# Three attention loops in one kernel: the place of the transposes of attended rows, and of the second reduction of maxima

## What was changed

In the unmasked attentions TensorE's `turn_attended` of item n - 3 is issued ahead of `maxima` of item n + 1 and no longer behind it. In the masked attention VectorE issues both reductions of item n + 1 at the head of its step, then `normalise`, `add_output` and `restate`, where `restate` is now of the item whose output has just been added, and no longer of the one before. The rest is as it was.

```diff
--- before.py
+++ after.py
@@ -974,11 +974,13 @@
             for n in range(B + 4):
                 if 2 <= n < B + 2:
                     weigh_values(n - 2)
+                if not windowed and 3 <= n < B + 3:
+                    turn_attended(n - 3)
                 if n + 1 < B:
                     maxima(n + 1)
                 if n == 1:
                     hold_clock(pe, env, ps[:, 7, 0:P], 4)
-                if 3 <= n < B + 3:
+                if windowed and 3 <= n < B + 3:
                     turn_attended(n - 3)
                 if 2 <= n < B + 2:
                     turn_sums(n - 2)
@@ -1230,14 +1232,18 @@
             for n in range(B + 5):
                 if n + 1 < B:
                     maxima(n + 1, 0)
-                if n >= 5:
+                    if windowed:
+                        maxima(n + 1, 1)
+                if n >= 5 and not windowed:
                     restate(n - 5)
                 if 2 <= n < B + 2:
                     normalise(n - 2)
-                if n + 1 < B:
+                if n + 1 < B and not windowed:
                     maxima(n + 1, 1)
                 if 4 <= n < B + 4:
                     add_output(n - 4)
+                    if windowed:
+                        restate(n - 4)
                 if n == AHEAD + 4:
                     normal_ahead(dve, t, env, 1, restated, AHEAD, rows_only=windowed)
 
```

## The computation

```python
# B=16 items, S=128 rows, 16 heads of 16
q, k, v = heads(layernorm(x) @ Wq.T + bq), heads(ctx @ Wk.T + bk), heads(ctx @ Wv.T + bv)
scores = einsum('bhqd,bhkd->bhqk', q, k) / sqrt(16)
# attention 1 only: scores = where(abs(i - j) <= 64, scores, -inf)
out = softmax(scores, axis=-1) @ v
x = x + merge(out) @ Wo.T + bo
```

## Where the time went without the edit

| what | value |
|---|---|
| measured, median of 3 | 1991.34 us |
| profiled execution | 1996.39 us |
| its span | 1994.7 us |
| busy over the span: PE, DVE, ACT, POOL | 90%, 75%, 58%, 23% |
| reductions of the maxima (L1162, 96 times) | 116.4 us busy, 1220 ns each, 42.1 us idle before them |
| 360 to 455 us (attention 1): PE, DVE, ACT, POOL busy | 78.3, 73.4, 59.2, 53.9 us; granted clock 1.00 |
| 1385 to 1465 us (attention 2) | 71.5, 61.3, 59.8, 30.4 us; granted clock 1.00 |
| 1580 to 1655 us (attention 3) | 66.0, 58.7, 53.2, 25.2 us; granted clock 0.98 |

### Profiler output for the unedited kernel

One profiled execution on the slowest core, in us unless ns is written; L12 is line 12 of the kernel. 1 busy time (PEld: TensorE's weight loads), 2 busy tenths in 40 slices (PEclk: granted clock), 3 DMA queues, 4 the chain that ended last, 5 costly groups with the idle time before them and its releaser, 6 DMA issues. The chain is left out here.

```text
span 1994.7 us, 41448 instructions
## 1 busy us (share of the span) xinstructions
PE 1787.3 (90%) x16120; PEld 1319.5 (66%) x16120; DVE 1499.5 (75%) x3084; ACT 1161.6 (58%) x1946; POOL 456.9 (23%) x525
## 2 busy tenths in 40 slices
PE   7959888886799999999999999997888897799997
PEld 6944456565366666666666666765766476688886
DVE  6987887787778777777777777677866786688885
ACT  3534884665455566666666666554752573477774
POOL 0000401361035422222100000001310330255664
PEclk9979999998899999999999999998989897899999
DMA  6120321002122222222100000004000302688885
GB/s 220 45 93 11 111 101 54 2 3 97 43 96 96 83 75 78 83 75 78 51 22 22 22 1 1 1 1 162 3 23 26 138 3 84 204 255 241 241 253 110
DMA packets 102401, 164.84 MB, mean 83 GB/s; under 512 B 14912, under 2 KB 75392, under 8 KB 101024
## 3 DMA queue, kind: packets, MB, share of 16 engines
q1 hardware_dynamic: 85696, 124.52, 18.8%
q0 software_dynamic: 16512, 37.68, 6.5%
HBM read 126.24 MB, written 38.03 MB: 82 GB/s over the span
## 5 line engine op out<-in xcount | busy, mean ns | idle before, releaser
L2831 PE MATMUL sl_ps_eo<-sl_w,sl_hT 128*128 128x256 f16 x3072 | 353.0, 273 | 0.8 <-DVE sl_hT L3125 0.7
L2808 PE MATMUL sl_ps_h<-sl_slot_inT,sl_w 128*128 128x512 f16 x1536 | 339.3, 379 | 5.5 <-ACT sl_h L2951 5.5
L2831 PEld LDWEIGHTS sl_ps_eo<-sl_w,sl_hT 128*128 128x128 f16 x3072 | 298.5, 98 | 35.8 <-DVE sl_hT L3125 1.3
L2951 ACT ACTIVATE sl_h<-sl_ps_h,sl_b1T 128x512 f32<-128x512 f32 x256 | 175.7, 687 | 175.4 <-PE sl_ps_h L2808 158.5
L2808 PEld LDWEIGHTS sl_ps_h<-sl_slot_inT,sl_w 128*128 128x128 f16 x1536 | 149.6, 98 | 182.6 <-ACT sl_h L2951 9.5
L3125 DVE TENSOR_TENSOR sl_hT<-sl_h,sl_hT 128x512 f16<-128x512 f32 x256 | 184.5, 723 | 90.3 <-ACT sl_hT L2954 85.8
L1162 DVE TENSOR_REDUCE at_neg_max<-at_ps 128x8 bf16<-128x1024 f32 x96 | 116.4, 1220 | 42.1 <-PE at_ps L863 42.1
L2328 PE MATMUL mo_ps_h<-mo_xgT,mo_w 128*128 128x256 f16 x1104 | 127.5, 277 | 5.8 <-issue 4.6
L3139 DVE SCALAR_TENSOR_TENSOR sl_result<-sl_ps_eo,sl_b 128x256 f32<-128x256 f32 x128 | 54.3, 424 | 94.3 <-PE sl_ps_eo L2831 90.7
L2339 PE MATMUL mo_ps_eo<-mo_w,mo_hT 128*128 128x256 f16 x1104 | 124.3, 273 | 0.6 <-DVE mo_y L2580 0.6
L2328 PEld LDWEIGHTS mo_ps_h<-mo_xgT,mo_w 128*128 128x128 f16 x1104 | 108.8, 99 | 21.9 <-issue 7.7
(11 more groups left out here) (485 smaller groups left out, 3870.0 us busy)
## 6 DMA issues: line engine op xcount, KB each, us to landing
mo_w_raw<-in_L_ffn_W SPq DMA_DIRECT2D x46, 1024.0 KB, 7.9
sl_w_in<-in_L_ffn_w SPq DMA_DIRECT2D x16, 1024.0 KB, 5.4
value_rows<-sl_xn POOLq DMA_DIRECT2D x32, 256.0 KB, 2.3
at_v<-value_rows SPq DMA_DIRECT2D x8, 1024.0 KB, 12.5
sl_xn<-keys POOLq DMA_DIRECT2D x16, 256.0 KB, 2.9
sl_xn<-values POOLq DMA_DIRECT2D x32, 128.0 KB, 2.5
mo_b<-in_L_ffn_b SPq DMA_DIRECT2D x23, 128.0 KB, 5.1
keys<-qf_w_inT SPq DMA_DIRECT2D x10, 256.0 KB, 2.2
```

What stands on the lines that cost most here:

```text
L2808: last = pe.matmul(ps_h[:, j % 2], w1[:, e % 2, w, k, j * P:(j + 1) * P], slot_inT[:, q % 2, x, k].rearrange("p b s -> p (b s)"), start=(k ...
L2831: last = pe.matmul(ps_eo[:, b % 2, 0:D], hT[:, hp, j, b * P:(b + 1) * P], w2[:, e % 2, w, j], start=(j, a) == (0, 0), stop=(j, a) == (HJ - ...
L2951: act.activation(h[:, j % 2], ps_h[:, j % 2], ACT.Gelu, bias=b1T[:, q // G4, j:j + 1], scale=1.0 / W_SCALE).then_inc(h_ready, 1)
```

## Timing with the edit

Change in run time: +0.32%.

The changed kernel takes 1999.13 us (median of 9 runs, 1992.04 to 2004.9) against 1993.92 us for the kernel before (9 runs). The ratio is 1.0032, with a 95% interval of 1.0017 to 1.0046: about 6.4 us more (3.4 to 9.2 us). The interval lies wholly above 1, so the kernel is slower.

What follows compares the result with a forecast made beforehand. The prediction took a ring of waits in the three attention loops, not an engine's load, to set the time. Its terms gave 1991.3 + 7.8 - 7.7 = 1991.4 us; it predicted 1991.5 us, range 1984 to 2000.

Steps and rivals of the forecast that it cites:

- a loss of 7.8 us in the two unmasked attentions: Unmasked attentions: transposes ahead of the maxima products cost 0.39 us for each of ten items, twice: +7.8 us.
- a gain of 7.7 us in the masked one: Masked attention: window products start 0.59 us earlier in the 13 items with normalisation between the reductions: -7.7 us.
- Both mechanisms: Unmasked: transposes wait for VectorE's sum and delay its reduction, +7.8 us. Masked: both reductions first free the window products, -7.7 us.
- 0.39 us an item for the transposes: Unmasked attentions: after the sum's end, 0.14 us wait and 0.23 us weight loading; products at 1424.39 instead of 1424.00.
- 0.59 us an item gained in the masked attention: Masked attention: with both reductions first, window products follow the exponentials, starting at 407.51 instead of 408.10.
- VectorE's room: Masked attention: VectorE was idle for 0.94 us before its next reduction, so its order could take the 0.59 us gain.
- the ring: All three attention loops: items follow one another through a ring of waits, about 4.40 us an item unmasked, 5.54 us masked.
- The forecast that VectorE could not absorb the delay: Unmasked attentions: VectorE's sum and reduction both stand in the ring, so it can use none of the 0.39 us.

Runs made afterwards that it cites:

- the run with the wait alone: Kernel before, plus TensorE's wait for item n - 5's output sum ahead of the unmasked maxima products, transposes left behind them; one run, 1986.45 us.

## Review

### Why the prediction was wrong

It forecast no change (1991.5 us): a loss of 7.8 us in the two unmasked attentions against a gain of 7.7 us in the masked one. The kernel became slower by 0.32%; its 1999.13 us still lie inside the stated range of 1984 to 2000 us, but the balance that was to give no change did not hold. Both mechanisms and both signs were right. Both terms were mis-sized, in the same direction, and they no longer cancelled.

**The main cause of the slower kernel: in the unmasked attentions the transposes of attended rows stand in a row behind VectorE's output sum and ahead of VectorE's next reduction.** TensorE may not write the transposes' bank before VectorE has read the output from it. VectorE makes that sum as its last instruction before the reduction, and the reduction needs the products that now stand behind the transposes. In the changed kernel the sum ends at 1407.08, transposes start at 1407.23, products at 1407.55, the reduction at 1408.00. The items are 4.89 us apart, and they were 4.40 us apart. With this half of the change alone the kernel took 10.5 us more (interval 6.4 to 14.7 us), and with the other half alone 4.2 us less; together that is +6.3 us, and the whole change measured +6.4 us. With it kept, but VectorE's sum and second reduction both issued earlier and its statistics for the next layer norm later, the items were 4.47 us apart and the whole kernel, with the masked gain, stood at a ratio of 0.9995 (0.9979 to 1.0010).

**Step that failed first: 0.39 us an item for the transposes.** The wait was sized rightly (0.14 us forecast, 0.15 us in the trace). The transposes were priced at the 0.23 us of their weight loads. From their start to that of the products it is 0.32 us, at times 0.39 us (1446.29 to 1446.68). That makes 0.49 us an item, and +4.70 and +5.16 us in the two loops, +9.9 us in sum (about +9.3 us without the steps at a lower granted clock), not +7.8 us. The 0.23 us was right for the old place. In the kernel before, the same four transposes stand ahead of the turning of the sums, which starts 0.23 us after them:

```profile
1424.34 0.40 PE L927 MATMUL at_ps<-at_ident_h,at_att_parts 128*128 128x128 f16 x4
1424.57 0.61 PE L918 MATMUL at_ps<-early_ident,at_sumsT 128*128 128x128 f32 x4
```

Ahead of the products, which are made of parts of 32 rows, it is 0.32 us. Why the new place costs more was not tried.

**Step that failed second: 0.59 us an item gained in the masked attention.** It assumed that the exponentials would end last for the window products once both reductions came first. Another wait did. Both reductions ahead of the normalisation delay it, the value products wait for it to free their bank (0.34 us of idleness of TensorE), and the window products stand behind them. Measured: 5.10 us an item for 5.54 us, a gain of 0.44 us, and 5.47 us over the loop (4.73 us with this half alone, where the kernel was 4.2 us faster, interval 0.4 to 7.8 us). With the second reduction moved behind the normalising product, the idleness was gone and the items were 4.96 us apart, 0.58 us less than before the change. The prediction had looked at VectorE's room (0.94 us idle) and at GpSimd's masks, which indeed stayed off the ring, but not at what the later normalisation holds back.

**In sum:** the loops give +4.39 us by the two traces (about +3.8 us without the steps at a lower clock), and the runs gave +6.4 us (3.4 to 9.2 us). The rest is within the scatter. The forecast that VectorE could not absorb the delay held, as its idle time before the reduction grew from 0.43 to 0.92 us.

One guard can be read off the code only. The Trainium skill, in "PSUM — Partial Sum Buffer", section "Terms", says that TensorE's write and VectorE's read of one bank and quadrant at the same time are an error. By the code, that is what both waits above guard against. No run here took them away.

The profile page has PE at 90% busy, which might suggest that removing TensorE work or waiting somewhere is what counts. The Trainium skill, in "Perfetto Trace Analysis", section "Optimization Strategy", advises to find the gaps between slices of an engine and what instruction ends each of them. Here the traces agree: PE was busy for 71.5 of 80 us in attention 2 before the change, and with the unmasked half alone the gap of 0.36 us ahead of its transposes, ended by VectorE's output sum, names the cause. On VectorE the same loss shows as 0.92 us of idleness before the reduction, where it was 0.43 us.

### What to carry to other kernels

Before work is moved ahead of a product, list the waits that it brings with it and find where the awaited instruction stands in its own engine's order. If it is the last one before the consumer of the product, wait and work add up on the ring; here 0.08 us and 0.07 us apart made 0.49 us together. Price the moved work from its first start to the start of what will follow it in the new place, as a reading from the old place can be too short (0.23 us for 0.32 us). Before loops of two single traces are compared, see whether the granted clock was the same in them. When two effects nearly cancel in a sum, the error of each term decides the sign, and the second-latest wait of every consumer has to be checked as well as the one that ends last now.

### What the runs showed of the hardware

- The same VectorE sum released TensorE's f16 transposes 0.15 us after its recorded end (1407.08 to 1407.23), but the maxima products, in the run with the wait alone, only 0.06 us after it (1420.01 to 1420.07). The Trainium skill, in "Perfetto Trace Analysis", section "DVE / Act Engine Instruction", says that the spread of a semaphore update to the other engines lies outside the recorded window. Both gaps agree with that in sign. Why they differ was not tried. The missing 0.09 us is about what the run with the wait alone stayed below its forecast (4.48 us for 4.56 us).
- Four f16 transposes of 128 x 128 took 0.23 us from their start to that of the turning of sums (1424.34 to 1424.57, kernel before), and 0.32 to 0.39 us to that of the f16 products of 32 rows (1407.23 to 1407.55 and 1446.29 to 1446.68, changed kernel).
- The granted clock of one and the same early step of an unmasked loop differed between loops and executions: 4.40 us at 1.00 (attention 2 of both kernels) or 5.75 us at 0.70 (attention 3 of the kernel before). In the second case TensorE had been busy for 0.60 of the 3.55 us two steps earlier, in the kernel before's attention 2 for 4.02 of 5.40 us. But in the run with sum and second reduction early the clock fell in attention 2 as well (to 0.70), behind 3.98 of 5.35 us. What decides is open.
- Executions of one kernel scatter by up to 18 us (1981.74 to 1999.8 us for the kernel before, 29 runs) along with the mean granted clock: 0.963 in its shortest execution, 0.955 in its longest. Single executions of two kernels that differ by 5 us can come out in either order, as the two profiled ones did.
